# Expert tiles of a transformer layer: weighted results added to a sum in memory as they are made, and the tiles spread over more steps

## The chip, the cores and the metric

The kernel runs on one core of a Trainium2 chip. The metric is the device time of one launch, in microseconds (us). The core has five engines that run their own instruction lists and wait for each other by semaphores: PE (TensorE, matrix products), DVE (VectorE), ACT (ScalarE), POOL (GpSimd) and SP (SyncE, which here only starts transfers).

## The reference

Two sequences of 512 tokens, 256 wide, go through one layer: a layernorm, then causal attention (16 heads of 128) and a mixture of experts side by side, both added to the input.

```python
x = L0_attn_query                               # (2, 512, 256)
xn = layernorm(x)
x = x + attn(xn) + ffn(xn)
# attn: q, k, v = xn @ w + b; softmax(q k^T / sqrt(128), causal) @ v @ w_o + b_o
# ffn, shared part: (silu(gate) * up) @ se_down.T * sigmoid(xn @ shared_gate_w.T)
# ffn, experts: the 4 largest of 60 softmax probabilities of a token are its weights cw
def step(acc, ews):
    w13_e, w2_e, cw_e = ews                     # (352, 256), (256, 176), (1024,)
    gu_e = x @ w13_e.T
    h = silu(gu_e[:, :I]) * gu_e[:, I:]         # I = 176
    return (acc + cw_e[:, None] * (h @ w2_e.T), None)
```

The kernel computes an expert only for the tokens that chose it.

## The kernel before, in words

**Products.** Each f32 operand is split into a high part (a rounded copy, made by ACT) and a low part (the rest, made by DVE or POOL). A product is three passes, low by high, high by low, high by high (`three`, line 549).

**Ahead of the steps.** The shared part of the ffn runs on PE. Meanwhile SP fills `x_slots` in device memory with zeros (16 transfers, line 336), the router gives every pair of token and choice a row there, and POOL scatters the normalized tokens (`scatter`, line 483: 32 indirect transfers of 128 rows). `x_slots` is 91 tiles of 128 rows; each tile belongs to one expert.

**Steps.** All engines then go through 33 steps (`step` of each engine, driven by `run_steps`; steps 8 to 19 are a hardware loop). Step u does the attention of unit u (a head of one sequence), the projections and scores of unit u+1, the values of u+2, the output product of u-1, and from step 2 on four expert tiles. Step 24 holds the last three tiles; steps 25 to 32 have attention alone. The order of the work in a step is written out by hand, one list for each engine.

**A tile.** SP loads the expert's weights `wup` and `wdn` into rings of eight (`load_tile`, line 338) and the token rows `x_t`. ACT makes the high parts of the weights (`up_high`, `down_high`), POOL the low parts (`up_low`, line 494; `down_low`, line 501). PE turns the tokens (`turn_tokens`), multiplies (`tile_up`), ACT and DVE make the hidden values (`tanh`, `hidden`), PE turns them (`turn_hidden`) and multiplies again (`tile_down`, line 735). The 176 hidden columns are two blocks of 88, so the second product is two blocks of three passes. ACT copies the result to `y_sb` (`result`, line 993), SP stores it in `y_slots`.

**Combining.** From step 25 on POOL gathers for each 128 tokens the four result rows (`fetch`, line 508), and DVE adds them, weighted, to `acc` (`combine`, line 1303), in steps 26 to 31. `acc` also takes the attention output (`add_output`, line 1285) and is stored at the end.

**Waits that the prediction speaks of.** In a step of PE `tile_up` waits for the tokens and `up_low`, `turn_hidden` for `hidden`, the second half of `output` for the low part of the next unit's keys (`low_with_bias` on DVE, behind `key_high` on ACT), `scores` for `weights_low`. On ACT the first `up_high` waits until all scatters have landed (line 974).

Of the kernel before, what the change touches and what calls it, by code (L numbers as in the profile page):

```python
# [22 lines left out]
P = 128  # L23
# [4 lines left out]
HC = D // P  # L28
# [3 lines left out]
IH = I // 2  # L32
# [6 lines left out]
RING = 8  # L39
SPLITS = 4  # L40
PER_STEP = 4
FIRST_STEP = 2
MIXED_END = 25

COMBINED_AT = {26: (0, 1), 27: (2, 3), 28: (4,), 29: (5,), 30: (6,), 31: (7,)}
# [49 lines left out]
def tile_of(n, s):  # L95

    return 16 * n + s
# [7 lines left out]
def combined_before(u):  # L105

    if not isinstance(u, int):
        return 0
    return sum(len(ts) for step, ts in COMBINED_AT.items() if step < u) + (1 if u in COMBINED_AT else 0)


def in_mixed(u):
    return not isinstance(u, int) or u < MIXED_END


def layer_kernel(nc, x, w_qk, w_v, w_o, b_v, b_o, gates, se_up, se_down, w_up, w_down, out):
    with ExitStack() as ctx:
# [6 lines left out]
        x_slots = nc.dram_tensor("x_slots", [TILES * P, D], F32)  # L124
        y_slots = nc.dram_tensor("y_slots", [TILES * P, D], F32)
# [27 lines left out]
        x_t = sb("x_t", [P, RING, D])  # L153
        y_sb = sb("y_sb", [P, RING, D])
        assert 2 * RING >= NH
# [9 lines left out]
        region.close()  # L165
        region = ExitStack()
        got = sb1("got", [P, TOPK, D])
        region.close()
        wup = sb("wup", [P, RING, HC * 2 * I])

        region = ExitStack()
# [15 lines left out]
        wdn = sb("wdn", [IH, RING, 2 * D])  # L187
# [8 lines left out]
        hT_r = sb("hT_r", [IH, 2, 2, 2 * P], F32R)  # L196
# [12 lines left out]
        xn = sb1("xn", [P, TT, D])  # L209
# [13 lines left out]
        wdn_r = sb("wdn_r", [IH, 2, SPLITS, 2 * D], F32R)  # L223
        sil = sb("sil", [P, 2, I])
        hid = sb("hid", [P, 2, I])
# [9 lines left out]
        zeros = sb1("zeros", [P, D])  # L235
# [11 lines left out]
        zeroed, scattered, out_st = sem("zeroed"), sem("scattered"), sem("out_st")  # L247
        ld_up, ld_dn = ([sem(f"ld_{n}{k}") for k in range(RING)] for n in ("up", "dn"))
        ld_xt = [sem(f"ld_xt{k}") for k in range(RING // 2)]
        y_st = [sem(f"y_st{k}") for k in range(RING // 2)]  # L250
        fetched = [sem(f"fetched{k}") for k in range(4)]
# [29 lines left out]
        combined = sem("combined")  # L281
# [6 lines left out]

        a_oth_act = sem("a_oth_act")
# [4 lines left out]
        def _(sp):  # L294
# [34 lines left out]
            for g, buffer in enumerate((x_t, y_sb)):  # L329
                sp.dma_start(buffer[:, :, :], w_o[g * RING:(g + 1) * RING].rearrange("h p n -> p h n")).then_inc(ld_wo_all[g], 16)  # L330
            sp.wait_ge(const0, 1)
            flat = x_slots.rearrange("(p r) d -> p r d", p=P)
# [23 lines left out]
            sp.wait_ge(scattered, 16 * TOPK * TT)  # L356
            for k in range(0, RING, 2):
                sp.dma_start(x_t[:, k:k + 2, :], tile_rows(x_slots, k, 2)).then_inc(ld_xt[k // 2], 16)

            def cycle(n, s):  # L360
                i = tile_of(n, s)
                if exists(i, TILES) and exists(i + RING, TILES):
                    load_tile(i + RING, s % RING)
                    if s % 2 == 0:
                        count = min(2, TILES - i - RING) if isinstance(i, int) else 2
                        sp.wait_ge(e_xTp, i + 2)
                        sp.dma_start(x_t[:, s % RING:s % RING + count, :],
                                     tile_rows(x_slots, i + RING, count)).then_inc(ld_xt[s % RING // 2], 16)
                if s % 2 and exists(i - 3, TILES):
                    k = (s - 3) % RING  # L370
                    count = min(2, TILES - i + 3) if isinstance(i, int) else 2
                    sp.wait_ge(e_yc, i - 3 + count)
# [1111 lines left out]
```

## Time and profile before

| | us |
|---|---|
| median of 3 runs (672.89 to 674.88) | 674.35 |
| profiled execution | 673.29 |
| its span, first to last instruction | 671.5 |
| PE busy in the span | 630.9 |
| DVE / ACT / POOL busy | 478.1 / 421.3 / 414.3 |

The profiled execution lies 1.06 us under the median, and its span 1.8 us under its own time. Busy time of PE counts matrix products whose ends are modelled, so it tells where PE had work, not that it ran at its best. All times below are from the start of the span.

### The profile page before, as it was taken

Reading aid. Unit: us, or ns where it says so; the run is one execution under the profiler, and the core shown is the slowest. Engines: PE = TensorE matmul, PEld = TensorE weight load, DVE = VectorE, ACT = ScalarE, POOL = GpSimd, SP = SyncE. Lnnn points to the kernel's source line nnn. Section 1 sums busy time; section 2 is a strip of 40 time slices with the busy share of each in tenths; the row PEclk is TensorE's granted clock in tenths of the full one; section 3 lists DMA queues with packets and bytes.
Section 4 is the critical chain, followed back from the end, with each engine's and each line's share of the span. In section 5 each row is a group of like instructions: output and inputs, shape, how many; then the busy total and the mean of one; then the engine's idle time right before and its main releaser. Section 6 shows DMA issues by size and latency. Waiting matters only on the chain.

```text
span 671.5 us, 14095 instructions
## 1 busy us (share of the span) xinstructions
PE 630.9 (94%) x4189; PEld 568.9 (85%) x4189; DVE 478.1 (71%) x1114; ACT 421.3 (63%) x1053; POOL 414.3 (62%) x372
## 2 busy tenths in 40 slices
PE   6989887999999999999999999999999999966984
PEld 4878776999999999999999999999999998855874
DVE  5479665777777777777777777777777776766774
ACT  3533234777777777777777777777787775433341
POOL 3660676976667676776569766677767761655320
PEclk8799999999999999999999999999999999999898
DMA  4999934656665755556555565556556112112120
GB/s 172 262 360 332 301 126 154 196 162 206 177 184 159 212 169 162 173 178 199 169 184 169 155 200 171 169 178 191 174 164 185 48 64 67 53 55 63 42 77 33
DMA packets 73535, 109.02 MB, mean 162 GB/s; under 512 B 6401, under 2 KB 48321, under 8 KB 73481
## 3 DMA queue, kind: packets, MB, share of 16 engines
q1 hardware_dynamic: 70409, 99.97, 48.5%
q0 software_dynamic: 3072, 8.39, 4.0%
q8 instruction: 26, 0.43, 0.3%
q14 instruction: 28, 0.23, 0.1%
HBM read 79.24 MB, written 29.10 MB: 161 GB/s over the span
## 4 chain that ended last, share of the span: by engine, by line
PE 73%; SPq 8%; POOL 5%; DVE 4%; issue 3%; DMA 3%; ACT 2%; DVEq 0%; ACTq 0%; POOLq 0%
PE bank L549 62%; SPq L336 5%; POOL x_slots L486 5%; PE bank L682 4%; PE bank L757 3%; PE bank L768 3%; SPq L304 2%; DMA x_slots<-zeros 2%; DVE acc L1310 1%; PE bank L666 1%; DVE probT_r L1266 1%; DMA got<-y_slots,slot 1%; SPq L330 1%; POOL got L512 1%; DVE acc L1298 1%
## 5 line engine op out<-in xcount | busy, mean ns | idle before, releaser
L498 POOL TENSOR_TENSOR wup_r<-wup,wup_r 128x704 fp32r<-128x704 f32 x91 | 154.7, 1700 | 96.2 <-ACT wup_r L983 96.2
L505 POOL TENSOR_TENSOR wdn_r<-wdn,wdn_r 88x512 fp32r<-88x512 f32 x91 | 117.5, 1291 | 34.6 <-ACT wdn_r L991 34.4
L549 PE MATMUL bank<-xnT_r,wqk_r 128*128 128x512 f32 x384 | 102.8, 403 | 3.7 <-DVE v_r L1259 1.5
L549 PE MATMUL bank<-wup_r,xT_r 128*128 128x352 f32 x546 | 106.0, 329 | 0.0
L549 PEld LDWEIGHTS bank<-wup_r,xT_r 128*128 128x128 f32 x546 | 88.0, 189 | 2.2
L549 PEld LDWEIGHTS bank<-xnT_r,wqk_r 128*128 128x128 f32 x384 | 68.6, 188 | 18.9 <-issue 5.8
L923 ACT ACTIVATE prob<-bank,nmaxs 128x128 f32<-128x128 f32 (+3 forms) x128 | 67.0, 528 | 27.3 <-DVE nmaxs L1254 27.3
L549 PE MATMUL bank<-kT_r,qT_r 128*128 128x256 f32 (+2 forms) x384 | 81.4, 341 | 1.2 <-DVE probT_r L1266 1.2
L549 PE MATMUL bank<-wdn_r,hT_r 88*128 88x256 f32 x546 | 81.9, 286 | 0.0
L549 PEld LDWEIGHTS bank<-wdn_r,hT_r 88*128 88x128 f32 x546 | 74.6, 190 | 2.1
L549 PE MATMUL bank<-probT_r,v_r 128*128 128x256 f32 (+2 forms) x384 | 73.2, 331 | 2.6 <-DVE acc L1298 2.6
L983 ACT ACTIVATE wup_r<-wup 128x704 fp32r<-128x704 f32 x91 | 72.5, 798 | 3.7 <-issue 3.7
L549 PE MATMUL bank<-wo_r,oT_r 128*128 128x256 f32 x384 | 58.2, 290 | 13.1 <-DVE kT_r L1241 11.6
L1249 DVE TENSOR_REDUCE nmax<-bank 128x1 f32<-128x128 f32 (+3 forms) x128 | 58.4, 483 | 15.1 <-PE bank L666 14.7
L549 PEld LDWEIGHTS bank<-probT_r,v_r 128*128 128x128 f32 x384 | 61.5, 194 | 7.3 <-issue 2.8
L549 PEld LDWEIGHTS bank<-wo_r,oT_r 128*128 128x128 f32 x384 | 52.1, 195 | 14.5 <-DVE kT_r L1241 12.6
L1266 DVE TENSOR_TENSOR probT_r<-bank,probT_r 128x512 fp32r<-128x512 f32 (+1 forms) x96 | 53.6, 592 | 15.0 <-ACT probT_r L942 15.0
L549 PEld LDWEIGHTS bank<-kT_r,qT_r 128*128 128x128 f32 x384 | 59.6, 197 | 2.8 <-issue 1.4
L512 POOL DMA_INDIRECT got<-y_slots,slot x32 | 31.2, 975 | 46.9 <-DVE acc L1310 31.5
L1002 ACT ACTIVATE y_sb<-bank 128x256 f32<-128x256 f32 x91 | 34.9, 384 | 40.0 <-PE bank L549 39.0
L991 ACT ACTIVATE wdn_r<-wdn 88x512 fp32r<-88x512 f32 x91 | 56.5, 621 | 0.0
L549 PE MATMUL bank<-wv_r,xnT_r 128*128 128x256 f32 x384 | 54.3, 291 | 0.0
(147 smaller groups left out, 1191.8 us busy)
## 6 DMA issues: line engine op xcount, KB each, us to landing
wup<-w_up SPq DMA_DIRECT2D x91, 352.0 KB, 3.5
wdn<-w_down SPq DMA_DIRECT2D x91, 176.0 KB
x_t<-x_slots SPq DMA_DIRECT2D x45, 256.0 KB, 2.7
y_slots<-y_sb SPq DMA_DIRECT2D x45, 256.0 KB, 2.5
x_slots<-zeros SPq DMA_DIRECT2D x11, 768.0 KB, 8.0
wqk_in<-w_qk SPq DMA_DIRECT2D x16, 257.0 KB, 3.4
x_slots<-zeros SPq DMA_DIRECT2D x5, 640.0 KB, 8.1
wv_in<-w_v SPq DMA_DIRECT2D x8, 256.0 KB, 3.9
```

What stands on the lines that cost most here:

```text
L336: sp.dma_start(flat[:, rows, :], zeros[:, None, :].to_broadcast([P, count, D])).then_inc(zeroed, 16)
L486: pool.indirect_dma_start(out=x_slots[:, :], out_offset=bass.IndirectOffsetOnAxis(ap=slot[:, j, t:t + 1], axis=0), in_=xn[:, t, :], in_off ...
L498: pool.tensor_tensor(wup_r[:, LO, s % SPLITS, :], wup[:, s % RING, :], value(wup_r[:, HI, s % SPLITS, :]), ALU.subtract).then_inc(e_up, 1)
L505: pool.tensor_tensor(wdn_r[:, LO, s % SPLITS, :], wdn[:, s % RING, :], value(wdn_r[:, HI, s % SPLITS, :]), ALU.subtract).then_inc(e_dn, 1)
L512: pool.indirect_dma_start(out=got[:, j, :], out_offset=None, in_=y_slots[:, :], in_offset=bass.IndirectOffsetOnAxis(ap=slot[:, j, t:t + 1] ...
L549: ins = pe.matmul(out_, stationary(a), moving(b), start=first and m == 0, stop=last and m == 2)
L923: ins = act.activation(prob[:, P_AT[q]:P_AT[q] + keys], banks[S_BANKS[bank]][:, at:at + keys], ACT.Exp, bias=nmaxs[:, b, q:q + 1], scale=S ...
L983: act.activation(wup_r[:, HI, s % SPLITS, :], wup[:, s % RING, :], ACT.Copy).then_inc(e_uph, 1)
L991: act.activation(wdn_r[:, HI, s % SPLITS, :], wdn[:, s % RING, :], ACT.Copy).then_inc(e_dnh, 1)
L1002: act.activation(y_sb[:, k, :], banks[Y_BANK][:, (s % 2) * D:(s % 2 + 1) * D], ACT.Copy).then_inc(e_yc, 1)
L1249: ins = dve.tensor_reduce(nmax[:, b, q:q + 1], banks[S_BANKS[bank]][:, at:at + (q + 1) * P], AX.X, ALU.max, negate=True)
L1266: dve.tensor_tensor(probT_r[:, LO, to:to + cols], banks[bank][:, 0:cols], value(probT_r[:, HI, to:to + cols]), ALU.subtract).then_inc(a_pt, 1)
```

## The change

Each row of `x_slots` gets two more columns: the token's weight for this choice, and its row number (rows that no token takes keep weight 0 and one of 128 spare row numbers). So ACT scales a tile's result by the weight in the copy that it makes anyway, and POOL adds the tile to `y_sum` in device memory by an indirect transfer that accumulates, one after the other (`add_result`). The store to `y_slots`, the gathers and the combining are gone; in step 31 `y_sum` is read back once and added to `acc`.

Tiles are three a step from step 2, and four in steps 20, 22, 24, 26 and 28, so that the last two fall into step 30. Three-tile steps have an order of their own. The weights' rings shrink from eight to six, `x_t` grows to twelve, loaded eight ahead.

The second product becomes five passes: the first 112 hidden columns in three; of the other 64 the high and the low part of the weights stand one above the other in one 128-row operand, and the hidden values are written twice, so two passes do for three. DVE writes the hidden values in two instructions (112 and 128 columns), POOL makes the low part in two.

```diff
-RING = 8
+RING = 6
+XRING = 2 * RING
+X_AHEAD = 8
-PER_STEP = 4
+PER_STEP = 3
-COMBINED_AT = {26: (0, 1), 27: (2, 3), 28: (4,), 29: (5,), 30: (6,), 31: (7,)}
+FOUR = (20, 22, 24, 26, 28)
+ROW = D + 2
...
+def cycles_of(u, j, n):
     if not isinstance(u, int):
+        return n, PER_STEP * (j - FIRST_STEP), PER_STEP
+    return 0, PER_STEP * (u - FIRST_STEP) + sum(v < u for v in FOUR), PER_STEP + (u in FOUR)
...
@@ SP @@
-                sp.dma_start(flat[:, rows, :], zeros[:, None, :].to_broadcast([P, count, D])).then_inc(zeroed, 16)
+                sp.dma_start(by_tile[:, rows, :], zeros[:, None, :].to_broadcast([P, count, ROW])).then_inc(zeroed, 16)
+            sp.dma_start(y_sum.rearrange("(t p) d -> p t d", p=P), zeros[:, None, 0:D].to_broadcast([P, TT + 1, D])).then_inc(y_zeroed, 16)
...
+                    if due(i + X_AHEAD - XRING + 2):
+                        sp.wait_ge(added, 16 * (i + X_AHEAD - XRING + 2))
+                    sp.dma_start(x_t[:, k:k + count, :], tile_rows(x_slots, i + X_AHEAD, count)).then_inc(ld_xt[k // 2], 16)
...
+            sp.wait_ge(added, 16 * TILES)
+            for b in range(BATCH):
+                half = slice(b * QT, (b + 1) * QT)
+                sp.dma_start(y_back[:, half, :], tile_rows(y_sum, b * QT, QT)).then_inc(ld_y[b], 16)
...
@@ POOL @@
             def scatter(j):
+                rows = xn[j % 2]
                 pool.wait_ge(slots_rdy, j + 1)
+                if j == 1:
+                    pool.wait_ge(xn2_rdy, 1)
+                if j >= 2:
+                    pool.wait_ge(scattered[j - 2], 16 * TT)
+                pool.tensor_copy(rows[:, :, D:D + 1], top[:, :, j:j + 1]).then_inc(w_rdy, 1)
+                pool.wait_ge(w_rdy, j + 1)
...
+                    pool.tensor_tensor(wdn_lo[:, s % SPLITS, :], wdn[:, s % RING, 0:D],
+                                       value(wdn_r[:, s % SPLITS, 0:D]), ALU.subtract)
+                    rest = wdn_r[0:I1, s % SPLITS, D:2 * D]
+                    pool.tensor_tensor(rest, wdn[0:I1, s % RING, D:2 * D], value(rest), ALU.subtract).then_inc(e_dn, 1)
...
+            def add_result(n, s):
+                i = tile_of(n, s)
+                if exists(i, TILES):
+                    pool.wait_ge(e_yc, i + 1)
+                    if i:
+                        pool.wait_ge(added, 16 * i)
...
+                    pool.indirect_dma_start(
+                        out=y_sum[:, :],
+                        out_offset=bass.IndirectOffsetOnAxis(ap=x_t[:, s % XRING, D + 1:ROW].bitcast(I32), axis=0),
+                        in_=y_sb[:, s % RING, :], in_offset=None, compute_op=ALU.add).then_inc(added, 16)
...
+                for m in range(count):
+                    up_low(at, s + m + 3)
+                    down_low(at, s + m + 2)
+                    add_result(at, s + m - 2)
...
@@ PE, tile_down @@
+                    three(to, lambda a: hT_r[:, b, a, 0:P],
+                          lambda a: (wdn_r[:, w, 0:D], wdn_lo[:, w, :])[a], last=False)
+                    pe.matmul(to, hT_r[:, b, LO, P:2 * P], wdn_r[:, w, D:2 * D], start=False, stop=False)
+                    pe.matmul(to, hT_r[:, b, HI, P:2 * P], wdn_r[:, w, D:2 * D], start=False, stop=True).then_inc(e_y, 1)
...
@@ ACT @@
-                    act.activation(y_sb[:, k, :], banks[Y_BANK][:, (s % 2) * D:(s % 2 + 1) * D], ACT.Copy).then_inc(e_yc, 1)
+                    act.activation(y_sb[:, k, :], banks[Y_BANK][:, (s % 2) * D:(s % 2 + 1) * D], ACT.Identity,
+                                   scale=x_t[:, s % XRING, D:D + 1]).then_inc(e_yc, 1)
...
+                if k == 4:
+                    act.activation(xn[1][:, :, 0:D], xn[0][:, :, 0:D], ACT.Copy).then_inc(xn2_rdy, 1)
...
@@ DVE @@
+            def add_experts(b):
+                half = slice(b * QT, (b + 1) * QT)
+                dve.wait_ge(a_acc, 2 * (UNITS - 1))
+                dve.wait_ge(ld_y[b], 16)
+                dve.tensor_tensor(acc[:, half, :], acc[:, half, :], y_back[:, half, :], ALU.add).then_inc(y_added, 1)
```

Where the order moves, the instruction lists show it. The first place is ACT in step 1, ahead of the first tile, from the copy of the queries on (`qT_r`, `kT_r`: queries and keys; `probT_r`: softmax weights; `wup_r`: first weights of a tile). Before:

```order
L909 ACTIVATE qT_r<-bank,bias_qk 128x512
L913 ACTIVATE kT_r<-bank,bias_qk 128x512
L942 ACTIVATE probT_r<-bank 128x512
L942 ACTIVATE probT_r<-bank 128x256
L942 ACTIVATE probT_r<-bank 128x512
L983 ACTIVATE wup_r<-wup 128x704 x2
```

and now:

```order
L943 ACTIVATE qT_r<-bank,bias_qk 128x512
L1013 ACTIVATE wup_r<-wup 128x704
L947 ACTIVATE kT_r<-bank,bias_qk 128x512
L976 ACTIVATE probT_r<-bank 128x512
L976 ACTIVATE probT_r<-bank 128x256
L976 ACTIVATE probT_r<-bank 128x512
L1013 ACTIVATE wup_r<-wup 128x704
```

The first `wup_r`, which waits for all scatters, now stands ahead of the keys and the softmax weights of this step.

The second place is DVE in the middle of a step with tiles (`rsum`: reciprocals of the softmax sums; `acc` from `bank`: the attention output; `sil`, `hid`: the hidden values of the step's second tile). Before:

```order
L1266 TENSOR_TENSOR probT_r<-bank,probT_r 128x512
L1271 RECIPROCAL rsum<-sums 128x4
L1319 SCALAR_TENSOR_TENSOR sil<-sil,bank 128x176
L1324 SCALAR_TENSOR_TENSOR hid<-sil,bank 128x176
L1298 SCALAR_TENSOR_TENSOR acc<-bank,rsum,acc 128x256 x4
```

and now, in a three-tile step:

```order
L1304 TENSOR_TENSOR probT_r<-bank,probT_r 128x512
L1309 RECIPROCAL rsum<-sums 128x4
L1333 SCALAR_TENSOR_TENSOR acc<-bank,rsum,acc 128x256 x2
L1351 SCALAR_TENSOR_TENSOR sil<-sil,bank 128x176
L1356 SCALAR_TENSOR_TENSOR hid<-sil,bank 128x112
L1359 SCALAR_TENSOR_TENSOR hid<-sil,bank 128x128
L1333 SCALAR_TENSOR_TENSOR acc<-bank,rsum,acc 128x256 x2
```

Two of the four output additions now stand ahead of the second tile's hidden values, which have become three instructions. PE, which waits for them, has at the same place now (`ident,prob`: softmax weights turned; `wo_r`: output product; `kT_r`: scores; `ident,hid`: hidden values turned):

```order
L696 MATMUL bank<-ident,prob 128x128 x6
L569 MATMUL bank<-wo_r,oT_r 128x256 x6
L569 MATMUL bank<-wup_r,xT_r 128x352 x6
L569 MATMUL bank<-wo_r,oT_r 128x256 x6
L569 MATMUL bank<-wdn_r,hT_r 128x256
L569 MATMUL bank<-wdn_lo,hT_r 128x256
L569 MATMUL bank<-wdn_r,hT_r 128x256
L760 MATMUL bank<-wdn_r,hT_r 128x256
L761 MATMUL bank<-wdn_r,hT_r 128x256
L569 MATMUL bank<-kT_r,qT_r 128x256 x6
L686 MATMUL bank<-maskb,identb 128x256
L771 MATMUL bank<-ident,hid 128x128
```

Before, the first output product stood behind `wup_r`, and the scores behind the turn of the hidden values.

The third place is POOL in the steps with tiles. Before, a tile was two rows (`wup_r`, `wdn_r`: low parts); now it is four, the last of them the accumulating scatter:

```order
L520 TENSOR_TENSOR wup_r<-wup,wup_r 128x704
L527 TENSOR_TENSOR wdn_lo<-wdn,wdn_r 128x256
L530 TENSOR_TENSOR wdn_r<-wdn,wdn_r 64x256
L541 DMA y_sum<-y_sb,x_t 1152x256
```

The scatter waits on POOL for the tile's result and for the scatter before it, and the next tile's low parts are queued behind it.

## Rows read from the trace of the kernel before

**Rows 1.** The page: busy time of each engine, share of the span, instructions.

```profile
PE 630.9 (94%) x4189; PEld 568.9 (85%) x4189; DVE 478.1 (71%) x1114; ACT 421.3 (63%) x1053; POOL 414.3 (62%) x372
```

**Rows 2.** Table of stretches, steps 3 to 10: length, busy PE, PEld, DVE, ACT, POOL, clock, DMA.

```profile
130.00:280.00 150.00, 149.75 (x1046) 139.34 (x1045) 111.53 (x258) 113.08 (x291) 104.69 (x85) 1.00 0.61 182
```

**Rows 3.** Timeline of PE from step 24 on: start, length, work, [idle time before].

```profile
550.79 1.64 PE L549 MATMUL bank<-xnT_r,wqk_r 128*128 128x512 f32 x6
...
568.57 1.55 PE L549 MATMUL bank<-xnT_r,wqk_r 128*128 128x512 f32 x6
...
580.02 1.56 PE L549 MATMUL bank<-xnT_r,wqk_r 128*128 128x512 f32 x6
...
620.71 1.65 PE L549 MATMUL bank<-wo_r,oT_r 128*128 128x256 f32 x6 [4.90 <-DVE kT_r L1241]
...
642.00 1.56 PE L549 MATMUL bank<-xnT_r,wqk_r 128*128 128x512 f32 x6
...
655.48 1.31 PE L682 MATMUL bank<-ident,prob 128*128 128x128 f32 x10 [2.26 <-ACT prob L923]
```

**Rows 4.** Chain that ended last, up to the first tile: start, length, work.

```profile
26.81 2.82 SPq L336
...
68.87 1.15 POOL x_slots L486
...
108.74 2.41 DMA x_slots<-xn,slot
111.21 2.60 DMA x_t<-x_slots
```

**Rows 5.** Timeline of PE in step 1 and at the start of step 2.

```profile
106.40 1.69 PE L549 MATMUL bank<-wo_r,oT_r 128*128 128x256 f32 x12
...
113.86 0.44 PE L768 MATMUL bank<-ident,x_t 128*128 128x128 f32 x2 [3.49 <-DMA x_t<-x_slots]
114.05 2.74 PE L549 MATMUL bank<-wv_r,xnT_r 128*128 128x256 f32 x12
...
119.15 1.64 PE L549 MATMUL bank<-xnT_r,wqk_r 128*128 128x512 f32 x6
```

**Rows 6.** Timeline of PE in the middle of a four-tile step.

```profile
204.56 0.88 PE L549 MATMUL bank<-wdn_r,hT_r 88*128 88x256 f32 x6
205.28 0.88 PE L549 MATMUL bank<-wo_r,oT_r 128*128 128x256 f32 x6
206.07 0.42 PE L757 MATMUL bank<-ident,hid 128*88 128x128 f32 x2
```

**Rows 7.** Timeline of DVE at the same place.

```profile
205.27 0.30 DVE L1319 SCALAR_TENSOR_TENSOR sil<-sil,bank 128x176 f32<-128x176 f32 x1
...
205.67 0.34 DVE L1324 SCALAR_TENSOR_TENSOR hid<-sil,bank 128x176 f32<-128x176 f32 x1
...
205.93 1.65 DVE L1298 SCALAR_TENSOR_TENSOR acc<-bank,rsum,acc 128x256 f32<-128x256 f32 x4
```

**Rows 8.** Groups of instructions, shapes apart: line, engine, work | busy us, mean ns | idle.

```profile
L1339 DVE TENSOR_TENSOR xT_r<-bank,xT_r 128x256 fp32r<-128x256 f32 x91 | 37.2, 409 | 2.7 <-ACT xT_r L972 2.7
```

**Rows 9.** Timeline of POOL in four-tile steps (low parts of wdn, wup, wo).

```profile
204.45 1.29 POOL L505 TENSOR_TENSOR wdn_r<-wdn,wdn_r 88x512 fp32r<-88x512 f32 x1
205.70 1.71 POOL L498 TENSOR_TENSOR wup_r<-wup,wup_r 128x704 fp32r<-128x704 f32 x1
207.36 1.30 POOL L505 TENSOR_TENSOR wdn_r<-wdn,wdn_r 88x512 fp32r<-88x512 f32 x1
...
336.92 0.74 POOL L447 TENSOR_TENSOR wo_r<-wo_in,wo_r 128x256 fp32r<-128x256 f32 x1
```

**Rows 10.** Transfers by line: work, count, KB each, median us from issue to landing.

```profile
acc<-x SPq DMA_DIRECT2D x2, 512.0 KB, 4.2
...
got<-y_slots,slot POOLq DMA_INDIRECT x32, 2.8
```

**Rows 11.** Timeline of ACT in step 31: the last attention product has ended.

```profile
664.39 0.60 ACT L947 ACTIVATE oT_r<-bank 128x512 fp32r<-128x512 f32 x1 [6.80 <-PE bank L549]
```

More of the change, by code:

```diff
@@ L186, in layer_kernel @@
         region.close()
-        wdn = sb("wdn", [IH, RING, 2 * D])
+        region = ExitStack()
+        y_back = sb1("y_back", [P, TT, D])
+        region.close()
+        wup = sb("wup", [P, RING, HC * 2 * I])
+        wdn = sb("wdn", [P, RING, 2 * D])
+        sb("rest_of_first", [P, 880])
         region = ExitStack()
@@ L208, in layer_kernel @@
         s_hid_sb = sb1("s_hid_sb", [CW, 2, SEQ])
-        xn = sb1("xn", [P, TT, D])
+        xn = [sb1(f"xn{k}", [P, TT, ROW]) for k in range(2)]
         onehot = sb1("onehot", [P, TOPK, TT, E], BF16)
@@ L328, in _ @@
             sp.dma_start(bo_sb[:, :], b_o.to_broadcast([P, D])).then_inc(ld_bias, 16)
[L329 to L332, printed above, removed]
+            sp.dma_start(x_t[:, :, 0:D], w_o[0:XRING].rearrange("h p n -> p h n")).then_inc(ld_wo_all[0], 16)
+            sp.dma_start(y_sb[:, 0:NH - XRING, :], w_o[XRING:NH].rearrange("h p n -> p h n")).then_inc(ld_wo_all[1], 16)
+            sp.wait_ge(const0, 2)
+            by_tile = x_slots.rearrange("(t p) d -> p t d", p=P)
             for k in range(ZERO_PARTS):
@@ L355, in _ @@
             sp.wait_ge(bias_part_rdy, NH)
-            sp.wait_ge(scattered, 16 * TOPK * TT)
-            for k in range(0, RING, 2):
+            for j in range(TOPK):
+                sp.wait_ge(scattered[j], 16 * TT)
+            for k in range(0, X_AHEAD, 2):
                 sp.dma_start(x_t[:, k:k + 2, :], tile_rows(x_slots, k, 2)).then_inc(ld_xt[k // 2], 16)
@@ L420, in _ @@
             pool.iota(iota_p[:, :], pattern=[[1, 1]], base=0, channel_multiplier=1, allow_small_or_imprecise_dtypes=True).then_inc(const2, 1)
+            for k in range(2):
+                pool.iota(xn[k][:, :, D + 1:ROW].bitcast(I32), pattern=[[P, TT], [1, 1]], base=0, channel_multiplier=1).then_inc(const2, 1)
             def seup_split(c):
@@ L980, in up_high @@
                     elif isinstance(i, int) and i == 0:
-                        act.wait_ge(scattered, 16 * TOPK * TT)
+                        for j in range(TOPK):
+                            act.wait_ge(scattered[j], 16 * TT)
                         act.wait_ge(s_y, TT)
@@ L1196, in bias_heads @@
                 for h in heads:
-                    rows = (x_t, y_sb)[h // RING][:, h % RING, :]
+                    rows = x_t[:, h, 0:D] if h < XRING else y_sb[:, h - XRING, :]
                     if h == 0:
@@ L1347, in step @@
                     low_with_bias(u + 1, j1, 0)
-                if isinstance(u, int) and u in COMBINED_AT:
-                    combine(COMBINED_AT[u][0], u - 1)
-                hidden(n, s)
+                hidden(at, s)
                 if following:
```

340 lines of the change are left out of this document (169 added, 171 removed).

## The prediction

> **What bounds the kernel now.** I read the page first: PE is busy for 94% of the span, no other engine for more than 71% [rows 1]. Then the table of stretches: in steps 3 to 10 PE is busy 149.75 of 150 us at the full granted clock (1.00), DVE 111.5, ACT 113.1, POOL 104.7 [rows 2]. So a step with tiles lasts as long as PE's work in it. Then the timeline of PE, step by step. Steps 2 to 23 take (550.79 - 119.15) / 22 = 19.62 us each [rows 3, 5]. Step 25, without tiles, takes 580.02 - 568.57 = 11.45 us, nearly without waits. But the six steps 25 to 30 last 642.00 - 568.57 = 73.4 us up to the start of step 30 alone, 14.7 each, since PE waits twice almost 5 us for the low part of the keys, which stands behind the combining on DVE (one of the two is shown [rows 3]), and runs part of that stretch at half the clock. Last the chain of waits: up to the first tile it runs through the zeros (26.81 to 68.87), the 32 scatters on POOL ((108.74 - 68.87) / 31 = 1.29 us each, the last landed at 111.15) and the load of x_t [rows 4]. PE waits 3.49 us there [rows 5]: any delay of that chain is paid in full.
>
> **Steps 2 to 30.** A tile costs PE (19.62 - 11.45) / 4 = 2.04 us. Six passes of the second product take 205.28 - 204.56 = 0.72 us, 0.12 each [rows 6]; with five a tile costs 1.92. So a three-tile step is 11.45 + 5.76 = 17.21 us, a four-tile step 19.13. There are 23 and 5 of them up to step 29. Step 30 ran 642.00 to 655.48, 13.48 us with the 2.26 at its end; it gets two tiles and one second product more, 2 x 1.92 + 0.6 = 4.4, together 17.9.
>
> To this comes a wait of PE that the new DVE order makes, at the turn of the second tile's hidden values. Before, DVE ends them at 206.0 and PE needs them at 206.07: just in time [rows 6, 7]. Now two output additions stand ahead (0.41 each, a quarter of 1.65), and the values are two instructions: by the slope between 176 columns (0.34 [rows 7]) and 256 (0.409 [rows 8]) they take 0.58 instead of 0.34. They end at 206.0 + 0.82 + 0.24 = 207.06. PE has a pass less (0.12), but six score products and a mask (0.8) ahead, and arrives at 206.7: it waits 0.4 us. A four-tile step keeps its DVE order and loses 0.24 + 0.12, again 0.4. Bounds are 0, if DVE's earlier work moves up with PE's, and 0.8, if the whole of the two additions shows. 28 x 0.4 = 11.2.
>
> Sum: 23 x 17.21 + 5 x 19.13 + 17.9 + 11.2 = 520.6 us. Before, the same stretch, 119.15 to 655.48, was 536.3. **Gain 15.7.** Two things make it: 91 passes (10.9), and tiles where the tail had waits; the new waits take back 11.2.
>
> Other engines in a three-tile step. DVE has 111.53 / 150 x 19.62 = 14.6 us in a four-tile step, loses a tile (1.5) and gets 3 x 0.24: 13.8 of 17.6. POOL had 13.7, of which 4 x (1.66 + 1.25) = 11.6 are tiles [rows 9] and 2.1 weights of the attention. Now a tile is 1.66, two subtractions of 256 columns at 0.74, and a scatter at 1.29: 4.43, a step 15.4 of 17.6. In a four-tile step it is 19.8 of 19.5, which the neighbours make up. So POOL stays hidden, with little to spare. PE's two tile products wait for low parts made most of a step ahead.
>
> **Before the first tile.** The zeros: as many rows, each 1,032 bytes for 1,024. At least the 0.8% of bytes, 0.3 us of 42.06; at most a quarter, 10, if rows off a line are dear. I take 2, near the low end, since the number of rows is the same. The transfer that zeroes y_sum is queued behind them on SP and moves the first weight loads by some 4 us, which wait for nothing before the scatters end.
>
> The Trainium skill (DMA: Bandwidth & Descriptors, How a descriptor splits into AXI transactions) says that a read which doesn't start on a 256-byte line begins at the line below and pays for the bytes between. By it, taken for writes too, such a row needs on average some 37 beats for 32, my estimate, the zeros 6.6 us more instead of 2, and the sum would be 4.6 us higher. No run here shows rows of 1,032 bytes.
>
> The scatters: as many, and before each eight a copy of the weights on POOL with a wait for it, 0.35 us each by estimate (between 0 and the 0.74 of a 256-column instruction [rows 9]): 1.4. The wait for the scatters two choices earlier is met, as ten us lie between.
>
> Step 1: the first weight copy on ACT, which waits for all scatters, now stands ahead of the key copy and the softmax weights. Before, PE went on to 113.86 - 3.49 = 110.37 before it waited [rows 5]. Now it stops after half of the output product, at 107.1, and 110.37 - 107.1 = 3.2 us of its work are left for behind the wait. They are added: **3.2** (between 0, if ACT's three instructions end before x_t lands, and 6.5, if they run at half the clock, as the 12 value products behind the wait did, 2.74 us at 114.05).
>
> ACT's second copy of xn (2,048 columns, at most some 2 us) is hidden by the wait of PE for the scatters, which grows; without that wait it would cost its length once. SP's load of x_t now waits for the scatter of the tile three back, with the weights of the tile six ahead queued behind it; that is some 12 us before ACT needs them.
>
> **The end.** In step 31 the result of the last tile is copied about 654.7, on the old scale. Then the scatter: landing between the gather's 2.8 us and twice that [rows 10], 3.5 taken; the read of y_sum, 4.2 as for 512 KB of x, and 0.4 for the issue; two additions of 1,024 columns, between 1.0 and 4 x 0.41 each, 1.3 taken. That is 665.4, where before the last attention product had ended at 664.39 [rows 11], and DVE must do this ahead of the last output copy: **+1.0** (0 to 4). The gathers and combining cost POOL and DVE nothing any more.
>
> **Sum.** 673.29 - 15.7 + 2 + 1.4 + 3.2 + 1.0 = 665.2 us against the profiled execution's own time. That execution lay 1.06 us below the median of the runs shown; on that scale I forecast **666 us**. By the bounds of the zeros, of step 1 and of the end, the forecast alone reaches from 658 to 674.
>
> **Rivals.**
>
> *The waits don't come* (chance 0.18). DVE has 3.8 us idle in a three-tile step and might do its additions earlier than I laid out. Then 11.2 us fall away, and with cheaper zeros the time is 653. For it speaks that step 25 ran almost dense without any tile to fill gaps; against it that DVE's row ended within 0.1 us of PE's need.
>
> *The gain goes into waits* (chance 0.14). Fewer tiles leave less between a product and the next that needs its result: exponentials, values and hidden values all pass ACT and DVE. If a step waits 0.75 us instead of 0.4, 28 x 0.35 = 9.8 us more: 676, no change. The same results if five passes take the time of six (10.9).
>
> *The accumulating scatter becomes the bound* (chance 0.18). Each scatter waits on POOL for the one before it, and the next tile's low parts stand behind. The trace has no accumulating transfer; a gather lands in 2.8 us, the last scatter landed in 2.41. While a scatter is under way POOL has 3.1 us of other work, so up to 4.4 nothing is lost. Three per step fit up to 17.6 / 3 = 5.9 us, seven in a pair of a four- and a three-tile step up to 37.1 / 7 = 5.3. From about 5.6 on (5 x 2.1 = 10.5 us lost) the kernel is slower than before; at 6.0 it loses 23 x 0.4 + 5 x 4.5 = 31.7 us: 698. An issue of 2.2 us instead of 1.29 would do the same through POOL's own time: 3 x 5.34 + 2.1 = 18.1 a step. The Trainium skill (DMA: Bandwidth & Descriptors, Rules for kernel authors) says that an accumulating transfer reads its destination and writes it later with nothing holding the bytes in between, and that one must wait for the earlier one's semaphore: the code's wait agrees, and no run here shows its price.
>
> **How the numbers follow.** The forecast has 0.50. 0.3%, 2 us, is what a measurement of this kernel can tell from no change. The forecast and the rival without waits give faster, 0.68. No change takes 0.10 from the rival of the waits; slower 0.22, the scatter's 0.18 and 0.04 of a wait above 0.8 with dear zeros. The range of 650 to 684 takes in the fast rival, the waits up to 1.0 us a step (28 x 0.6 = 16.8), and dear zeros; what it leaves out is most of the scatter's case and a little below.
>
> **What would show it.** In the changed profile: three-tile steps 17.6 us apart, with a wait of some 0.4 us ahead of the turn of the second tile's hidden values, and none elsewhere; 0.6 us for a second product; accumulating scatters issued in 1.3 us and landed in 3 to 4.4, POOL's waits for the one before near nothing; step 2 starting at 126 instead of 119; the first scatter at 71; steps 25 to 30 no longer waiting for keys; DVE's additions of y_back near 663. Steps above 18.2 us with PE waiting for POOL's low parts would make the scatter's rival right; a first scatter after 75 would make the zeros dear; steps of 17.2 without waits the fast one.

## The result, and the profile after

The changed kernel takes **713.94 us** (median of 4 runs, 708.51 to 715.03) where the kernel before takes 674.26 (4 runs, 672.89 to 674.88): 1.0571 times as long, 95% interval 1.0538 to 1.0604. Forecast were 666 us, faster.

The profiled execution has a span of 711.1 us for 671.5. I cut both at the same places of PE's timeline, the first query and key product of a step (`bank<-xnT_r,wqk_r`): the start of step 2, of step 20, of step 30, and the end.

| stretch, us | before | forecast | after | after less before |
|---|---|---|---|---|
| up to step 2 | 119.15 | 125.75 | 130.23 | +11.1 |
| steps 2 to 29 | 522.8 | 502.7 | 534.9 | +12.0 |
| step 30 to the end | 29.5 | 34.9 | 46.0 | +16.5 |
| span | 671.5 | 663.4 | 711.1 | +39.6 |

The forecast column is put together from the terms of the prediction: 119.15 + 2 + 1.4 + 3.2, then 23 x 17.61 + 5 x 19.53, then 29.50 + 4.4 + 1.0. So the three stretches miss it by 4.5, 32.2 and 11.1 us.

The page of the changed kernel, busy time of each engine (to [rows 1]), and the table of stretches, from 130 to 280 us (columns and stretch as in [rows 2]):

```profile
PE 625.2 (88%) x4098; PEld 556.2 (78%) x4098; DVE 493.0 (69%) x1182; ACT 425.3 (60%) x1047; POOL 540.0 (76%) x529
```

```profile
130.00:280.00 150.00, 142.20 (x955) 127.35 (x953) 114.47 (x267) 102.81 (x261) 124.70 (x119) 1.00 0.56 143
```

PE, which left 0.25 of 150 us unused in the kernel before, now leaves 7.8; POOL has gone from 104.7 to 124.7. No engine is full. Where do PE's gaps stand? Its timeline around step 6, the starts of two steps and every wait between them (start, length, work, [idle time before and what ended it]):

```profile
203.25 1.63 PE L569 MATMUL bank<-xnT_r,wqk_r 128*128 128x512 f32 x6
...
206.69 1.63 PE L569 MATMUL bank<-xnT_r,wqk_r 128*128 128x512 f32 x6 [0.86 <-DVE oT_r L1318]
...
214.49 0.33 PE L771 MATMUL bank<-ident,hid 128*128 128x128 f32 x1 [0.24 <-DVE hid L1359]
...
221.78 0.33 PE L771 MATMUL bank<-ident,hid 128*128 128x128 f32 x1 [0.97 <-DVE hid L1359]
...
223.28 1.63 PE L569 MATMUL bank<-xnT_r,wqk_r 128*128 128x512 f32 x6
```

This step takes 20.03 us instead of 17.6. The wait at 214.49 is the forecast one. Those at 206.69 and 221.78 are not: DVE is late with the attended values of the step before, and later with the third tile's hidden values. Over the whole span these are PE's two longest waits (us in all, times, longest):

```profile
PE bank L569 <- DVE oT_r L1318: 24.8, 12, 16.6
PE bank L771 <- DVE hid L1359: 24.4, 37, 4.4
```

But for the 16.6 us, which stand at the end, all of it falls into steps 2 to 29, where PE doesn't wait for POOL's low parts even once. What holds DVE up is seen one step earlier, at the same place, in the timeline of DVE and POOL together:

```profile
196.16 1.57 POOL L541 DMA_INDIRECT y_sum<-y_sb,x_t  x1 [4.14 <-DMA y_sum<-y_sb,x_t]
...
197.21 2.26 POOL L520 TENSOR_TENSOR wup_r<-wup,wup_r 128x704 fp32r<-128x704 f32 x1
...
197.95 2.93 DVE L1292 TENSOR_SCALAR nmaxs<-nmax 128x4 f32<-128x4 f32 x1
198.88 1.27 POOL L527 TENSOR_TENSOR wdn_lo<-wdn,wdn_r 128x256 fp32r<-128x256 f32 x1
199.57 1.27 POOL L530 TENSOR_TENSOR wdn_r<-wdn,wdn_r 64x256 fp32r<-64x256 f32 x1
...
200.79 0.32 DVE L1351 SCALAR_TENSOR_TENSOR sil<-sil,bank 128x176 f32<-128x176 f32 x1
...
201.01 1.55 POOL L541 DMA_INDIRECT y_sum<-y_sb,x_t  x1 [0.17 <-issue]
...
207.36 1.55 POOL L541 DMA_INDIRECT y_sum<-y_sb,x_t  x1 [1.68 <-DMA y_sum<-y_sb,x_t]
```

Two things stand here. First, POOL: from one scatter to the next it needs 201.01 - 196.16 = 4.85 us when it doesn't wait and has no attention weights to split (4.43 were forecast), and ahead of 196.16 and 207.36 it waits 4.14 and 1.68 us for the scatter before. Second, DVE: scaling four numbers a row, L1292, takes 2.93 us, and ends at 200.88, with POOL's last subtraction (199.57 + 1.27 = 200.84). Alone it takes 0.17:

```profile
L1292 DVE TENSOR_SCALAR nmaxs<-nmax x32: 169/326/3767, 84.6 to 677.4; 128x4 f32<-128x4 f32 x32
```

(shortest, median, longest in ns). Of its 32 executions 20 take over 0.2 us, and 19 of these end within 0.06 us after the end of a POOL instruction.

From step 20 on a third thing joins. Step 25 has the longest wait of that part; the timeline of POOL, SP, ACT and PE there:

```profile
565.26 1.55 POOL L541 DMA_INDIRECT y_sum<-y_sb,x_t  x1 [2.94 <-DMA y_sum<-y_sb,x_t]
...
569.09 0.39 SPq L375 DMA_DIRECT2D x_t<-x_slots  x1
...
570.24 0.34 SPq L350 DMA_DIRECT2D wup<-w_up  x1
...
574.37 0.79 ACT L1013 ACTIVATE wup_r<-wup 128x704 fp32r<-128x704 f32 x1 [6.21 <-DMA wup<-w_up]
575.07 0.30 ACT L984 ACTIVATE sil<-bank 128x176 f32<-128x176 f32 x1
...
576.37 0.33 PE L771 MATMUL bank<-ident,hid 128*128 128x128 f32 x1 [4.40 <-DVE hid L1359]
```

Read it downwards: the scatter of 565.26 lands at 569.08, and only then does SP go on, as its load of x_t waits for `added`; the weights queued behind it leave at 570.24, ACT gets them at 574.37, and the hidden values that stand behind that copy on ACT reach PE 4.40 us late. POOL's backlog has come back to PE through the queues of SP and ACT. And what is left of it stands at the end, in the chain of waits:

```profile
679.50 3.72 DMA y_sum<-y_sb,x_t
683.26 0.69 issue
683.95 3.69 DMA y_sum<-y_sb,x_t
687.68 0.84 issue
688.52 3.63 DMA y_sum<-y_sb,x_t
692.20 0.47 issue
692.89 3.77 DMA y_sum<-y_sb,x_t
697.10 4.77 DMA y_back<-y_sum
...
704.57 2.94 PE bank L569 x12
```

The last tile's result is copied at 679.47, but four scatters in a row are still to come, and DVE's additions of y_back stand ahead of the last attended values: PE waits 16.61 us up to 704.57.

TensorE's granted clock is lower around these long waits: 1.00 on average from 130 to 463 us, 0.84 from 570 to 580 around the wait of 4.40 us, and 0.50 (1.2 GHz) from 690 to the end: the last 12 products take 2.94 us, and 1.68 in the kernel without scatter of the next section, where the clock is 1.00 in that stretch.

### The profile page after: what moved, and what is told of

Read it like the earlier page. It is cut to its first block and busy times, and to the rows that moved or that the text cites. A ratio compares the mean times of both kernels' runs of the same rounds, so it can differ in the third digit from the quotient of the medians.

```text
span 711.1 us, 14049 instructions
## 1 busy us (share of the span) xinstructions
PE 625.2 (88%) x4098; PEld 556.2 (78%) x4098; DVE 493.0 (69%) x1182; ACT 425.3 (60%) x1047; POOL 540.0 (76%) x529
## 3 DMA queue, kind: packets, MB, share of 16 engines
q0 software_dynamic: 14640, 16.16, 15.1%
## 5 line engine op out<-in xcount | busy, mean ns | idle before, releaser
L541 POOL DMA_INDIRECT y_sum<-y_sb,x_t x91 | 141.7, 1557 | 74.4 <-DMA y_sum<-y_sb,x_t 54.3
L520 POOL TENSOR_TENSOR wup_r<-wup,wup_r 128x704 fp32r<-128x704 f32 x91 | 187.7, 2063 | 4.2 <-ACT wup_r L1013 4.0
L527 POOL TENSOR_TENSOR wdn_lo<-wdn,wdn_r 128x256 fp32r<-128x256 f32 x91 | 94.1, 1034 | 15.8 <-ACT wdn_r L1021 15.6
L530 POOL TENSOR_TENSOR wdn_r<-wdn,wdn_r 64x256 fp32r<-64x256 f32 x91 | 93.4, 1026 | 0.0
L569 PE MATMUL bank<-wo_r,oT_r 128*128 128x256 f32 x384 | 60.4, 296 | 28.6 <-DVE oT_r L1318 16.6
L569 PEld LDWEIGHTS bank<-wo_r,oT_r 128*128 128x128 f32 x384 | 53.2, 197 | 29.1 <-DVE oT_r L1318 16.9
L1369 DVE TENSOR_TENSOR hT_r<-bank,hT_r 128x256 fp32r<-128x256 f32 x91 | 38.5, 424 | 44.2 <-ACT xT_r L1001 43.9
L569 PEld LDWEIGHTS bank<-probT_r,v_r 128*128 128x128 f32 x384 | 59.3, 191 | 6.3 <-issue 2.2
L1032 ACT ACTIVATE y_sb<-bank,x_t 128x256 f32<-128x256 f32 x91 | 43.4, 477 | 24.3 <-PE bank L761 22.7
L1021 ACT ACTIVATE wdn_r<-wdn 128x512 fp32r<-128x512 f32 x91 | 57.3, 629 | 0.0
L1333 DVE SCALAR_TENSOR_TENSOR acc<-bank,rsum,acc 128x256 f32<-128x256 f32 x128 | 54.5, 473 | 2.1 <-PE bank L569 2.1
```

The costliest lines, as they stand in the source:

```text
L520: pool.tensor_tensor(wup_r[:, LO, s % SPLITS, :], wup[:, s % RING, :], value(wup_r[:, HI, s % SPLITS, :]), ALU.subtract).then_inc(e_up, 1)
L527: pool.tensor_tensor(wdn_lo[:, s % SPLITS, :], wdn[:, s % RING, 0:D], value(wdn_r[:, s % SPLITS, 0:D]), ALU.subtract)
L530: pool.tensor_tensor(rest, wdn[0:I1, s % RING, D:2 * D], value(rest), ALU.subtract).then_inc(e_dn, 1)
L541: pool.indirect_dma_start(out=y_sum[:, :], out_offset=bass.IndirectOffsetOnAxis(ap=x_t[:, s % XRING, D + 1:ROW].bitcast(I32), axis=0), in_ ...
L569: ins = pe.matmul(out_, stationary(a), moving(b), start=first and m == 0, stop=last and m == 2)
L1021: act.activation(wdn_r[:, s % SPLITS, :], wdn[:, s % RING, :], ACT.Copy).then_inc(e_dnh, 1)
```

## The experiments

Theory 1: POOL is the bound, by 4.85 us a tile and the wait of each scatter for the one before. Theory 2: DVE stands behind POOL's subtractions. The rivals: adding as such is dear, weights come late because the ring holds six tiles, or the transfers collide. The table has the same cuts as above; the first line is the changed kernel, and "a" is the mean of steps 2 to 19 (steps of three tiles).

| kernel | first scatter of tokens | step 2 starts | a | steps 2 to 29 | step 30 to end | median |
|---|---|---|---|---|---|---|
| changed | 75.63 | 130.23 | 18.48 | 534.9 | 46.0 | 713.9 |
| no scatter of results | 75.31 | 129.08 | 17.59 | 501.6 | 29.2 | 661.2 |
| plain scatter | 73.57 | 127.73 | 18.14 | 512.8 | 32.6 | 674.4 |
| scaling on ACT | 73.68 | 128.30 | 17.86 | 534.0 | 47.3 | 710.2 |
| two sums | 73.47 | 128.36 | 18.83 | 532.3 | 33.9 | 696.4 |
| both | 72.74 | 127.25 | 17.63 | 502.4 | 34.2 | 667.0 |
| six tiles' weights only | 74.35 | 128.33 | 18.84 | 533.2 | 39.2 | 702.2 |
| weights ahead of tokens | 74.07 | 128.27 | 18.37 | 534.3 | 48.0 | 713.7 |
| step 1's order | 74.89 | 127.65 | 18.36 | 532.2 | 48.6 | 710.2 |
| wide zeros | 65.89 | 120.38 | 18.46 | 537.4 | 46.1 | 706.5 |
| all fixes | 75.79 | 129.65 | 17.64 | 502.5 | 34.1 | 664.9 |
| all fixes, wide zeros | 65.10 | 116.78 | 17.63 | 502.5 | 30.7 | 652.8 |

**No scatter of results.**

```diff
-                    add_result(at, s + m - 2)
...
```

The other lines of this edit replace the waits for `added`, mostly by waits for ACT's copy of the result.

> The scatter of each tile's result is left out (and with it the routed experts' part of the output); nobody waits for it. Theory 1 (POOL is the bound: 4.85 us a tile and the wait for the scatter before): POOL is left with 3.2 us a tile and 2 us of other splits a step, the waits of steps 2 to 30 go and the sums are read back early: three-tile steps 17.5 instead of 18.5, four-tile steps 19.5, 29 us less there and 15 less at the end, 714 - 44 = 670 us (663 to 677). Theory 2 (DVE's scaling of the score maxima stands behind POOL's subtractions): POOL still subtracts as often, so three-tile steps stay at 18 or more and the time stays over 680. Rival (weights come late because the ring holds six tiles): the steps of four stay long, over 695.

Measured 661.21 us, 0.9812 (0.9784 to 0.9841) of the kernel before. Steps of three tiles now start 17.6 us apart, those of four 19.57, and PE's only waits inside them are these (waits of PE: idle us in all, times, longest):

```profile
PE bank L771 <- DVE hid L1357: 8.5, 28, 0.4
```

28 waits in 28 steps, 0.3 us each, at the second tile's hidden values. So the schedule with three tiles and five passes does what it should, and everything that steps 2 to 29 lost comes from the scatter and what waits for it. The ring of six tiles is not the bound. What was expected under theory 2, steps of 18 us or more, missed: POOL subtracts as often as before, but is busy for only 207 of the 317 us of steps 2 to 19 (286 of 333 in the changed kernel), and DVE's scaling takes 0.55 us in the median and 0.64 at most. So if DVE stands behind POOL, it does so for long only where POOL works without a pause.

**Plain scatter.**

```diff
-                        in_=y_sb[:, s % RING, :], in_offset=None, compute_op=ALU.add).then_inc(added, 16)
+                        in_=y_sb[:, s % RING, :], in_offset=None).then_inc(added, 16)
```

> The scatter overwrites rows instead of adding to them (the sums are left out; every wait stays). If adding is what makes a scatter land late, the quiet ones land in under 3 us instead of 3.75 and the time falls by over 10 us. If the price is the issue on POOL and one scatter waiting for another, it stays within 4 us of 714.

Measured 674.4 us, 1.0000 (0.9972 to 1.0029) of before. The first case of the expectation holds: adding instead of overwriting costs 39.5 us. The timeline of POOL in this kernel, from one scatter to the next:

```profile
209.23 1.00 POOL L541 DMA_INDIRECT y_sum<-y_sb,x_t  x1 [0.15 <-issue]
210.26 1.71 POOL L520 TENSOR_TENSOR wup_r<-wup,wup_r 128x704 fp32r<-128x704 f32 x1
211.94 0.74 POOL L527 TENSOR_TENSOR wdn_lo<-wdn,wdn_r 128x256 fp32r<-128x256 f32 x1
212.65 0.74 POOL L530 TENSOR_TENSOR wdn_r<-wdn,wdn_r 64x256 fp32r<-64x256 f32 x1
213.55 0.99 POOL L541 DMA_INDIRECT y_sum<-y_sb,x_t  x1 [0.16 <-issue]
```

4.32 us a tile, where adding takes 4.85, and the scatters land in 2.4 us at the least instead of 3.6. The page's rows for the queue that POOL fills (packets, MB, share of 16 DMA engines), with adding and without:

```profile
q0 software_dynamic: 14640, 16.16, 15.1%
```

```profile
q0 software_dynamic: 5904, 16.16, 6.5%
```

(14,640 - 5,904) / 91 is 96 packets fewer for each scatter. By the packets' own records a result goes out here in 32 of 4,096 bytes, 169 ns each in the median, and with adding in 128 of 1,024 bytes, 102 ns each. Theory 1 stands, and what it had left open gets a size: adding makes POOL's time for a tile 0.53 us longer and the landing 1.2. That the greater number of packets is the cause of both is likely, but wasn't tried by itself.

**Scaling on ACT.**

```diff
-                    dve.tensor_scalar(nmaxs[:, b, :], nmax[:, b, :], SCALE, None, ALU.mult).then_inc(a_max, 1)
...
+                    act.activation(nmaxs[:, b, :], nmax[:, b, :], ACT.Copy, scale=SCALE).then_inc(a_max, 1)
```

> The scaling of the negated score maxima (128x4, 0.17 us alone, up to 3.77 us in the changed kernel, always ending with a POOL instruction) moves from DVE to ScalarE. Theory 2: the waits for the third tile's hidden values and for the attended values (0.9 us each) go, steps 2 to 19 take 17.6 instead of 18.5: 714 - 16 = 698 us. Theory 1: POOL cannot do three tiles in less than 18.4 us, so what is gained there comes back as a longer backlog and later waits: 708 to 714.

Measured 710.19 us, 1.0509 (1.0457 to 1.0560). Both theories show: steps 2 to 9 take 16.9 to 17.9 us as theory 2 says, and steps 2 to 19 gain 11.0 us. But POOL can't follow: steps 20 to 29 take 662.29 - 449.85 = 212.4 us instead of 202.3, by waits like the one at 576.37 above.

**Two sums.**

```diff
+        y_sums = [nc.dram_tensor(f"y_sum{k}", [TOK + P, D], F32) for k in range(2)]
...
-                        pool.wait_ge(added, 16 * i)
+                        pool.wait_ge(added[s % 2], 16 * pair_of(n, s))
```

> Tiles add to two sums in turn, so that a scatter waits for the last but one; both sums are added at the end. Theory 1: the 54 us in which POOL waited for landings go, POOL needs 3 x 4.85 + 2 = 16.6 us for a three-tile step and keeps up: the steps from 20 on lose 14 of their 17 us too much, the end 11: 689 us, and 673 if the three-tile steps come down to 17.6 too. Theory 2: the three-tile steps stay at 18.5 (POOL subtracts back to back all the more), so 689 and not lower. If landings get longer with two in flight (over 8 us), nothing is gained: 710.

Measured 696.41 us, 1.0333 (1.0307 to 1.0359). Before its 91 scatters POOL waits for no landing any more (idle time before them by what ended it, us and times):

```profile
  issue: 13.7, 83
  ACT y_sb L1039: 7.2, 3
```

The end gains 12.1 us, steps 20 to 29 gain 8.9. But 689 us were expected: three-tile steps do not stay as they were, they get longer, 18.83: POOL now subtracts back to back, and the scaling on DVE takes 1.91 us in the median (L1299 here):

```profile
L1299 DVE TENSOR_SCALAR nmaxs<-nmax x32: 170/1910/2852, 86.0 to 672.9; 128x4 f32<-128x4 f32 x32
```

**Both together**: the two edits above, and no other.

> Two sums and the scaling on ScalarE together. If the two causes hold each other up (POOL's 16.6 us for three tiles is now under the 17.65 that the steps take without scatters, and DVE no longer stands behind POOL), steps 2 to 19 come from 18.8 to 17.65 us (21 less than with two sums alone) and the steps from 20 on from 39.6 to 38.1 a pair (7 less): 696 - 28 = 668 us (662 to 675). If the scaling on DVE was only a mark of POOL's lag and not a cause, little changes against two sums: 692 to 697.

Measured 666.96 us, 0.9881 (0.9856 to 0.9905) of the kernel before. In steps 2 to 29 either edit alone gained 0.9 and 2.6 us; together they gain 32.5, and the steps are as short as without any scatter. Each bound hid the other: each edit gains in one part of these steps (scaling on ACT up to step 19, two sums from step 20 on) and loses most of it again in the other.

**Six tiles' weights only.** Every second scatter of the changed kernel lands late: from 148 to 463 us the odd ones (counted from 0) take some 3.8, the even ones 5.7 on average. SP issues the weights of two tiles just then (201.40 to 204.12, while the scatter of 201.01 is under way).

```diff
-                    load_tile(i + RING, s % RING)
...
-                    act.wait_ge(ld_up[s % RING], 16 * (round_of(n, s) + 1))
+                    act.wait_ge(ld_up[s % RING], 16)
...
```

> The changed kernel loads the weights of the first six tiles only and uses them over again (the routed experts' part is then that of other weights). If the weights' packets, which fill the DMA engines when two tiles' loads go out together, are what makes every second scatter land in 5.6 us, these land in under 4.3 and POOL's 54 us of waits for landings shrink to under 15; POOL then needs 16.6 us for three tiles and the time is near that of two sums, 696 us (690 to 703). If the load of tokens or the split work is what delays them, they stay at 5.3 or more and the time within 5 us of 714.

Measured 702.24 us, 1.0428 (1.0383 to 1.0474). The scatters of that stretch, 51 of them, in the changed kernel and here (us from issue to landing, shortest, median, longest):

```profile
DMA to landing us min/median/max: 3.6/4.0/9.3
```

```profile
DMA to landing us min/median/max: 3.7/3.8/4.8
```

Without the weights' transfers the late landings are gone: it is these that delay every second scatter. POOL's waits for landings fall from 54.3 to 15.6 us, all of them after 463 us, and as with two sums the three-tile steps get longer, 18.84, by the same DVE instruction (median 1.91 us).

**Weights ahead of tokens.** In SP's order:

```diff
+                if exists(i, TILES) and exists(i + RING, TILES):
+                    load_tile(i + RING, s % RING)
                 if exists(i, TILES) and exists(i + X_AHEAD, TILES) and s % 2 == 0:
...
-                if exists(i, TILES) and exists(i + RING, TILES):
-                    load_tile(i + RING, s % RING)
```

> The changed kernel with SP's load of a tile's weights ahead of its load of tokens, which waits for an older scatter. If it is the burst of weights, let go when a scatter lands, that makes every other scatter land in 5.3 to 6.9 us instead of 3.75, the burst is split and these land in under 5: POOL's 54 us of waits shrink to 35 or less, 705 us. If the loads are bound by the ring and not by the order, nothing moves: 712 to 716.

Measured 713.66 us, 1.0615 (1.0579 to 1.0651): nothing. POOL waits 56.3 us for landings, 25 times, as before (54.3, 25 times): the next tile's weights stand behind this tile's x_t, so the queue is held just the same. SP issues an x_t at 206.40 here and the weights of two tiles from 207.54 to 211.44, close together again.

**Zeros in the new order**, in the kernel before, rows of 1,024 bytes.

```diff
-            flat = x_slots.rearrange("(p r) d -> p r d", p=P)
+            flat = x_slots.rearrange("(t p) d -> p t d", p=P)
```

> The kernel before, its zeros written in the order of the changed kernel (a row of each tile at a time, scattered over the buffer) but in rows of 1,024 bytes. The first scatter of tokens went from 68.9 to 75.6 us in the changed kernel, where both the order and the row (1,032 bytes) changed. If the order costs, it is near 75 here and the time 680; if the 8 bytes more do, it stays near 69 and the time near 674.

Measured 675.11 us, 1.0010 (0.9991 to 1.0030); the first scatter of tokens at 69.14 as in [rows 4]. The order costs nothing.

**Wide zeros.**

```diff
+        zeros = sb1("zeros", [P, ZERO_ROWS, ROW])
...
+                sp.dma_start(by_tile[k], zeros[:, 0:rows.stop - rows.start, :]).then_inc(zeroed, 16)
```

> The changed kernel, but six zero rows of 1,032 bytes lie side by side in SBUF and go out as one piece of 6,192 bytes (y_sum gets 768 rows for padding in place of 128). If a row of 1,032 bytes by itself is what made the zeros end 6.8 us later, the first scatter of tokens comes back to 69 from 75.6 and all that follows moves with it: 708 us. If the bytes or the later loads set it, the first scatter stays over 74 and the time at 714.

Measured 706.54 us, 1.0481 (1.0434 to 1.0528). The first scatter of tokens:

```profile
65.89 1.18 POOL L507 DMA_INDIRECT x_slots<-xn,slot  x1 [0.30 <-POOL xn L504]
```

That is 9.7 us earlier than in the changed kernel with as many bytes, and 3.0 earlier than with rows of 1,024 bytes. The cost was that of a row of 1,032 bytes as a piece by itself. In the other runs with such rows, whose programs are alike up to there, the first scatter stands between 72.74 and 75.79: the 6.8 us of the profiled execution are at the upper end of 3.9 to 6.9.

**Step 1's order.** ACT's first copy of tile weights goes behind the three copies of attention weights:

```diff
-                up_high(at, s + 3)
+                first = isinstance(u, int) and u == 1
+                if not first:
+                    up_high(at, s + 3)
...
                     weights_high(u, 2)
+                if first:
+                    up_high(at, s + 3)
```

> The changed kernel with that one move on ScalarE alone: in step 1 the first split of tile weights, which waits for the last scatter of tokens, stands behind the attention weights. If it held up the key copy and so TensorE (12.0 us), step 2 starts at 126 instead of 130.2 and the time falls by 4 to 710. If the tokens' own load and transposes come last anyway, step 2 starts within 1 us of where it did.

Measured 710.20 us, 1.0532 (1.0495 to 1.0570). Step 2 starts 2.6 us earlier, 0.7 of that from the zeros. PE's wait becomes another one:

```profile
120.70 0.69 PE L781 MATMUL bank<-ident,x_t 128*128 128x128 f32 x2 [9.37 <-DMA x_t<-x_slots]
```

So both expectations had a part: the copy did hold PE up, but with it gone the load of the tokens is next, and about half of the 3.7 us is won back.

**All fixes**: two sums, scaling on ACT, step 1's order, and DVE's additions moved:

```diff
-                    for k in (1, 0):
-                        add_experts(0, k)
-                        add_experts(1, k)
                 if now:
                     attended(u)
+                if isinstance(u, int) and u == UNITS - 1:
+                    for k in (1, 0):
+                        add_experts(0, k)
+                        add_experts(1, k)
```

> The run before with ScalarE's first split of tile weights put behind step 1's attention weights, and the adding of the sums put behind the last attended values on DVE. Step 2 starts 4 us sooner (it was 3.7 late in step 1), the end saves 1: 663 us, under the 674.4 of the kernel before. If the wait for the first tokens takes the place of the one removed, step 2 starts where it did: 667.

Measured 664.89 us, 0.9847 (0.9825 to 0.9868) of the kernel before. Its zeros ended 3 us later than in the run without the last two edits. Taken from the first scatter of tokens on, step 2 starts 0.7 us earlier than there (4 were expected), and the end is as long, 34.1 us for 34.2: the move of the additions gained nothing that shows.

**All fixes and wide zeros**, with the odd sum's two additions back ahead of `attended(u)`, the even sum's behind it.

> All fixes and the wide zeros, and the odd sum added ahead of the last attended values while the even one is still on its way: 664.9 - 6 for the zeros - 2 for the additions = 657 us. If the step's length is set by the tokens' loads and not by the zeros, 663.

Measured **652.80 us, 0.9697 (0.9674 to 0.9720) of the kernel before**, the fastest of the study. Step 2 starts 2.4 us before that of the kernel before, the end is 30.7 us long, and from 134 to 284 us (columns as above) PE is nearly full again beside a POOL at 135.9 of 150:

```profile
134.00:284.00 150.00, 147.53 (x1005) 133.90 (x1004) 109.67 (x272) 110.06 (x280) 135.86 (x129) 1.00 0.62 158
```

## Why the prediction was wrong

**What held.** The steps themselves: 17.21 and 19.13 us of PE work plus a wait at the second tile's hidden values. Without the scatter they take 17.59 and 19.57, and the wait is 0.3 us in each of 28 steps (0.4 taken): steps 2 to 29 take 501.6 us for a forecast 502.7. Step 1's own delay was 3.7 (130.23 - 118.58 less 119.15 - 111.15, from the last landing on) for 3.2.

**The step that failed** is the sentence "So POOL stays hidden, with little to spare", and with it the low chance (0.18) of the rival "the accumulating scatter becomes the bound". The scatter did become one of two bounds, though not by the way that the rival names: PE never waits for POOL's low parts, but for DVE, which POOL holds up by its subtractions and, through the queues of SP and ACT, by its backlog. The parts of the step:
- The issue was priced like that of the plain scatters of tokens, 1.29 us. Without adding that is right (4.32 a tile for 4.43); with adding a tile takes 4.85. That is 1.7 us for the issue, less than the rival's 2.2; by itself it would leave a step at 3 x 4.85 + 2.1 = 16.7 us, under 17.6.
- The landing was taken as one number, 3.5, against a threshold of 5.9 a tile. It is two in turn, 3.8 and 5.7, as the weights of two tiles leave when a scatter lands. A pair takes POOL 4.85 + 6.35 = 11.2 us (201.01 to 207.36 is the longer part). Three tiles are then 16.8, and with 2.1 for the attention's weights 18.9 at most, if none of the 2.1 is done while POOL would wait anyway. Some is: from 148 to 463 us POOL waits 24.0 us for landings, and 10.6 for ACT, for which it is early. So it needs some 304 of these 315 us, 17.9 for a three-tile step, by this estimate: over 17.6, but under the 18.48 that the steps take. There DVE's waits decide, and POOL's backlog from step 20 on. The threshold of 5.9 had left the 2.1 out: with all of them it is (17.6 - 2.1) / 3 = 5.2.
- The rival's price, 698, was short by 16: 11.1 of them at the end and 4.5 ahead of step 2. Its loss for steps 2 to 29, 31.7 us, comes near the 32.2 measured by luck: it takes every landing at 6.0 us, puts 24.5 of the 31.7 on steps 20 to 29, where 16.6 were lost, and has no DVE in it. At the end four scatters in series and the additions ahead of `attended` took 46.0 us instead of 34.9. The forecast had +1.0 there, bounded at 4: it assumed a POOL without backlog.

**What was not thought of at all** is DVE behind POOL. The prediction counted DVE and POOL as separate engines, each with time to spare. Yet the trace of before showed it: the scaling took 0.80 us in most steps where 0.17 is its own length, always up to the end of a POOL subtraction. There it cost next to nothing: PE waits 0.8 us in all in steps 2 to 23. In the new order the third tile's hidden values stand right behind it.

**The zeros** were mis-sized: +2 taken, near the low end, because the number of rows is the same; in the profiled execution they cost 6.8 (68.87 to 75.63), and 3.9 to 6.9 over the ten runs with such rows, by the piece of 1,032 bytes. The estimate in the prediction by the Trainium skill (DMA: Bandwidth & Descriptors, How a descriptor splits into AXI transactions) gave 6.6; it rounds 36.5 beats up to 37, and unrounded it is 5.9. The runs agree with either. With 0.7 us for the copies ahead of the scatters, where 1.4 were taken, and step 1's 0.5 more, the zeros' 4.8 make up the 4.5 us or so by which the start of step 2 missed.

The plain scatter shows how the 534.9 - 501.6 = 33.3 us that the scatter costs in steps 2 to 29 divide: 512.8 - 501.6 = 11.2 us for scattering at all, and 22.1 for adding. Of the 11.2 some 8.6 are waits of PE for DVE (17.1 us there, 8.5 without any scatter), whose scaling takes 0.65 us in the median and 2.45 at most; that moving the scaling would win back all of it was not tried. Not tried: whether POOL would keep up with less of its other work, say without the splits of the attention's weights.

## What to carry to other kernels

An engine that is off the critical path has a period of its own: add up its work for a step with the waits inside it, at the durations of the worse case, and ask in which queues (here SP's, ACT's, and DVE's at the end) a backlog of it would be found. Where two causes bound the same steps, each remedy alone can measure as next to nothing there (0.9 and 2.6 us here, 32.5 together), so a remedy that fails by itself is not yet refuted. And look for instructions that take longer than their own least time in the trace of before: 0.80 for 0.17 us was a warning that one could have read.

## What the runs showed of the hardware

- DVE's scaling of 128x4 values from SBUF to SBUF takes 0.17 us alone and up to 3.77 us beside POOL's subtractions; all 22 long ones of the kernel before, and 19 of 20 of the changed one, end with a POOL instruction. The Trainium skill (SBUF — State Buffer, SBUF: two separate sides) says that these two engines share a pair of ports, which a GpSimd instruction, or a DVE instruction in a 2-port mode or with two inputs in SBUF, holds for its whole length while the other waits. The ends in the trace agree with that, and one DVE instruction there lasts through three of POOL's in a row (197.95 to 200.88); in which mode the scaling runs the trace doesn't show.
- An accumulating scatter of 128 rows of 1,024 bytes goes out in 128 packets, a plain one in 32 of 4,096 bytes; it costs POOL 0.53 us more and lands 1.2 us later.
- 12 MB of zeros in pieces of 1,032 bytes let the first scatter start at 72.7 to 75.8 us, of 1,024 at 68.9 and 69.1, of 6,192 at 65.1 and 65.9.
